# A gated recurrence on one core: the update gate's first four matmuls moved behind the low part of the state, and the tanh moved ahead of the update gate's sigmoid

### What is the reference?

```python
def step(h, x_t):
    fused = jax.nn.sigmoid(jnp.concatenate([x_t, h], axis=-1) @ w_W + w_b)
    hidden_state, output_state = jnp.split(fused, 2, axis=-1)
    memory_state = x_t @ wx_W + wx_b + hidden_state * (h @ wh_W + wh_b)
    h_new = output_state * h + (1.0 - output_state) * jnp.tanh(memory_state)
    return (h_new, h_new)
_, hs = jax.lax.scan(step, h0, jnp.swapaxes(x, 0, 1))
return x + jnp.swapaxes(hs, 0, 1)
```

### Which lines change?

The four matmuls of Z with low weights and high state move from before the wait on the low state to behind the candidate's products. Twelve matmuls instead of 16 stand before that wait. On ScalarE, the tanh and its two waits move ahead of the wait on the update gate's sums and its sigmoid. VectorE now waits for a count of two for each step (both activations raise the semaphore), where it waited for the tanh alone. No instruction is added or taken away apart from that increment.

```diff
--- before.py
+++ after.py
@@ -127,7 +127,7 @@
         candidate_summed = sem("candidate_summed")
         candidate_copied = sem("candidate_copied")
         memory_ready = sem("memory_ready")
-        candidate_ready = sem("candidate_ready")
+        mix_operands = sem("mix_operands")
         unscaled_ready = sem("unscaled_ready")
         y_ready = sem("y_ready")
         y_out = sem("y_out")
@@ -287,16 +287,15 @@
                     nc.scalar.activation(reset_row(par, sg)[:, 0::2], gate_sums(bank_r[par], sg), ACT.Sigmoid, scale=to_one
                                          ).then_inc(memory_operands, 1)
 
-                    act.wait_ge(update_summed, n * BLOCK + (s + 1))
-                    nc.scalar.activation(mix_row[:, 2::MIX], gate_sums(bank_z[par], sg), ACT.Sigmoid,
-                                         scale=to_minus_one)
-
                     if s >= 1:
 
                         act.wait_ge(y_ready, n * BLOCK + s)
                     act.wait_ge(memory_ready, n * BLOCK + (s + 1))
                     nc.scalar.activation(mix_row[:, 1::MIX], memory[:, 1::2], ACT.Tanh, scale=to_one
-                                         ).then_inc(candidate_ready, 1)
+                                         ).then_inc(mix_operands, 1)
+                    act.wait_ge(update_summed, n * BLOCK + (s + 1))
+                    nc.scalar.activation(mix_row[:, 2::MIX], gate_sums(bank_z[par], sg), ACT.Sigmoid,
+                                         scale=to_minus_one).then_inc(mix_operands, 1)
 
                     act.wait_ge(carry_ready, n * BLOCK + (s + 2))
                     nc.scalar.activation(minus_state(new), state(new), ACT.Copy, scale=-1.0)
@@ -381,7 +380,7 @@
                                                  ALU.mult, ALU.add).then_inc(memory_ready, 1)
 
 
-                    dve.wait_ge(candidate_ready, t + (s + 1))
+                    dve.wait_ge(mix_operands, two_a_step)
                     nc.vector.tensor_tensor_scan(highs[:, new, :], mix_row, carry[:, q, :], 0.0,
                                                  ALU.mult, ALU.add).then_inc(high_ready, 1)
                     nc.vector.tensor_tensor_scan(carry[:, new, :], mix_row, carry[:, q, :], 0.0,
@@ -487,11 +486,11 @@
                     state_products(R, 1, high)
                     state_products(R, 0, high)
                     state_products(C, 1, high)
-                    state_products(Z, 1, high)
                     pe.wait_ge(low_ready, t + (s + 1))
                     state_products(R, 0, low).then_inc(reset_summed, 1)
                     state_products(C, 0, high)
                     state_products(C, 0, low).then_inc(memory_operands, 1)
+                    state_products(Z, 1, high)
                     state_products(Z, 0, high)
                     state_products(Z, 0, low).then_inc(update_summed, 1)
 
```

### Where does the old version spend its time?

How to read it: one execution, slowest core, us unless ns; L and a number is a source line. 1 busy time by engine, 2 the same in 40 slices (tenths; PEclk the granted TensorE clock), 3 DMA queues, 4 the chain that set the end, 5 groups by cost and what they waited for, 6 DMA issues and landing times.

```text
span 942.5 us, 55544 instructions
## 1 busy us (share of the span) xinstructions
PE 827.8 (88%) x22854; PEld 746.9 (79%) x22854; DVE 456.7 (48%) x2207; ACT 397.4 (42%) x2185; POOL 234.4 (25%) x1046
## 2 busy tenths in 40 slices
PE   3889889888898888898888888888988888888887
PEld 3888788888888788888888888888888888888886
DVE  5444444444444444444444444444444444444444
ACT  3444444444444444444444444444444444444443
POOL 3222222222222222222222222222222222222222
PEclk9555555555555555555555555555555555555555
DMA  2000000000000000000000000000000000000000
GB/s 87 4 11 11 11 11 3 8 11 11 11 11 0 11 11 11 11 6 6 11 11 11 11 0 11 11 11 11 6 5 11 11 11 11 0 11 11 11 6 6
DMA packets 10233, 10.29 MB, mean 11 GB/s; under 512 B 1264, under 2 KB 9712, under 8 KB 10224
## 3 DMA queue, kind: packets, MB, share of 16 engines
q1 hardware_dynamic: 9936, 10.10, 3.3%
q10 hardware_dynamic: 288, 0.07, 0.0%
HBM read 5.97 MB, written 4.19 MB: 11 GB/s over the span
## 4 chain that ended last, share of the span: by engine, by line
PE 62%; DVE 15%; ACT 14%; issue 8%; DMA 1%; SPq 0%; POOL 0%; ACTq 0%; POOLq 0%; DVEq 0%
PE bank_r L481 26%; PE bank_c L481 18%; PE bank_z L481 17%; DVE highs L385 15%; ACT bank_mix L298 10%; ACT bank_mix L291 4%; DMA wi<-w_input 1%; DVE wi L369 0%; DVE tops L326 0%; PE bank_c L439 0%; PE bank_z L439 0%; PE bank_r L439 0%; SPq L185 0%; ACT wi L270 0%; SPq L176 0%
## 5 line engine op out<-in xcount | busy, mean ns | idle before, releaser
L481 PEld LDWEIGHTS bank_r<-highs,ws 128*128 128x128 f16 x4096 | 149.2, 106 | 176.6 <-DVE highs L385 176.6
L481 PE MATMUL bank_r<-highs,ws 128*128 128x8 f16 x4096 | 192.6, 171 | 96.2 <-DVE highs L385 90.0
L380 DVE TENSOR_TENSOR_SCAN bank_memory<-bank_c,reset_rows 128x32 f32<-128x32 f32 x512 | 118.5, 232 | 306.2 <-ACT reset_rows L287 306.2
L242 POOL TENSOR_TENSOR unscaled<-carry,shrink 128x16 f32<-128x16 f32 x512 | 113.4, 221 | 598.1 <-DVE carry L387 598.1
L481 PE MATMUL bank_c<-highs,ws 128*128 128x8 f16 x4096 | 260.1, 174 | 0.0
L481 PE MATMUL bank_z<-highs,ws 128*128 128x8 f16 x4096 | 253.9, 168 | 0.0
L302 ACT ACTIVATE carry<-carry 128x16 f32<-128x16 f32 x512 | 115.9, 226 | 241.2 <-DVE carry L387 241.2
L385 DVE TENSOR_TENSOR_SCAN highs<-bank_mix,carry 128x48 f16<-128x48 f32 x512 | 131.6, 257 | 152.3 <-ACT bank_mix L298 152.3
L481 PEld LDWEIGHTS bank_z<-highs,ws 128*128 128x128 f16 x4096 | 188.4, 104 | 0.0
L481 PEld LDWEIGHTS bank_c<-highs,ws 128*128 128x128 f16 x4096 | 188.4, 104 | 0.0
L287 ACT ACTIVATE reset_rows<-bank_r 128x16 f32<-128x16 f32 x512 | 95.0, 186 | 165.6 <-PE bank_r L481 162.1
(11 more groups left out here) (69 smaller groups left out, 726.8 us busy)
## 6 DMA issues: line engine op xcount, KB each, us to landing
X<-x SPq DMA_DIRECT2D x33, 128.0 KB, 2.0
y<-X SPq DMA_DIRECT2D x32, 128.0 KB, 1.7
ws<-w_state SPq DMA_DIRECT2D x2, 384.0 KB, 3.7
wi<-w_input SPq DMA_DIRECT2D x2, 384.0 KB, 5.8
bias<-bias ACTq DMA_DIRECT2D x1, 64.0 KB, 4.2
h_sb<-h ACTq DMA_DIRECT2D x1, 8.0 KB, 3.5
```

The lines of the kernel that those rows point to most:

```text
L242: nc.gpsimd.tensor_tensor(unscaled[:, new, :], state(new), state_shrink.broadcast_to([P, G]), ALU.mult).then_inc(unscaled_ready, 1)
L380: nc.vector.tensor_tensor_scan(memory, hidden_row(par, sg), reset_row(par, sg), 0.0, ALU.mult, ALU.add).then_inc(memory_ready, 1)
L481: last = nc.tensor.matmul(step_sums(gate, par, sg, o), weights(ws, part, kc, gate, o), half_columns(half, q, kc), start=False, stop=True, ...
```

### What were the times without the change?

| | |
|---|---|
| median of 3 runs | 944.02 us (943.91 to 944.21) |
| the profiled execution | 944.26 us, span 942.5 us |
| busy share: PE, DVE, ACT, POOL | 88%, 48%, 42%, 25% |
| mean granted TensorE clock | 0.512 of full speed |

### What did the forecast say?

The prediction took a serial chain of 512 steps of 1.80 us, up to the last ScalarE result reaching VectorE's scan, as the bound. Saving 0.045 us in 480 steps, 22 us, gave 922 us, range 911 to 934.

### Did it help?

Run time stayed within half a per cent, up by 0.36%.

The changed kernel takes 947.63 us (median of 7 runs, 947.16 to 947.91) against 944.13 us before (943.91 to 944.78). The ratio is 1.0036 with a 95% interval of 1.0024 to 1.0047, so it is 3.5 us slower, 0.007 us for each of the 512 steps. The forecast was 922 us.

A forecast was written before the change was run, and what follows sets the result against it.

The forecast's parts named there:

- the low state's matmuls start earlier: On TensorE, low state usable at 502.84 instead of 502.91; R's sum, reset sigmoid and memory sum come some 0.07 us sooner.
- the tanh starts 0.51 us after the reset sigmoid: On ScalarE, the tanh no longer held back: 0.51 us after the reset sigmoid against 0.56, so it may start at 503.66.
- the prediction's own sum: Last activation on ScalarE starts at 503.74 instead of 503.78, saving 0.04 to 0.05 us a step; 480 steps times 0.045 us.
- the update sigmoid follows the tanh by 0.08 us: On ScalarE, the update sigmoid starts 0.08 us after the tanh, at 503.74, where the last activation started at 503.78.
- its sums, those of the update gate Z, are ready by then: Z's sums from TensorE end 0.03 us later, at about 503.68 for ScalarE, and are no longer the last input.
- The other side: TensorE restarts slowly, R's low part no sooner than 502.91, sigmoid 0.125 us behind tanh: near 980 us; slower by over 0.2%: 0.06.
- 942 us for the gap alone: On ScalarE, only the spacing from tanh to update sigmoid is 0.125 us: time near 942 us.

### Why was the prediction wrong?

**The main cause.** The tanh did not come sooner when the sigmoid left its place ahead of it, because in the kernel before it was already the memory sum that let it go, through an instruction that only waits: it started 0.34 us after the start of the memory sum before (503.44 to 503.78) and 0.33 us after it in the changed kernel (503.30 to 503.63). The sigmoid's release was only 0.05 us ahead of that (503.65 + 0.08 = 503.73). Now 0.08 us behind the tanh, the sigmoid came onto the chain. With the order of the two activations on ScalarE changed alone the kernel took 982.02 us against 944.27 us, 0.074 us a step more. The earlier matmuls of the low state gave 0.067 us a step back (982.02 to 947.63 us). The difference, 0.007 us a step, is the 3.5 us that were measured.

**That the low state's matmuls start earlier: right.** The prediction had everything up to the memory sum 0.07 us earlier. TensorE began the low part 0.36 instead of 0.42 us after the step's first matmul, and 34.4 us / 512 = 0.067 us a step came from it once the memory sum bounded the step. In the old order of ScalarE the same move was worth 4.9 us (939.33 us), because there the update gate's sums, which it delays by 0.04 us, were then the last to come.

**That the tanh starts 0.51 us after the reset sigmoid: wrong, and the step that failed.** The 0.51 us came from the first step of a block, the only one without the wait for GpSimd's addition (y_ready) ahead of the tanh, and was used for the 480 steps that have it. In the kernel before these took 0.56 us (503.22 to 503.78), and the first step of a block was itself shorter, 1.75 us instead of 1.80. The prediction took the difference, and the gap of 0.13 instead of 0.08 us behind the update sigmoid, for time that ScalarE spends between the two activations, so that it would vanish when the tanh came first. It is the time of a waiting instruction behind the memory sum, and it stayed: 0.56 us after the change. With the y_ready wait taken off the tanh in 448 steps of the changed kernel, 0.48 us was measured (501.41 to 501.89), and the kernel took 917.91 us. The miss of 25.6 us (947.63 - 922) is mostly this: 0.05 us times 480 steps is 24 us. What is left is within the rounding of the readings; the prediction's own sum gave 0.04 us a step (503.78 - 503.74) and it used 0.045, which is 2.4 us over 480 steps.

The forecast gain was in truth the price of the waiting instruction. The kernel before with one wait ahead of the tanh, and nothing else changed, took 921.73 us, close to the 922 us that were forecast for another edit. With one wait in both, the forecast edit was worth 3.8 us (921.73 to 917.91 us).

**Why the waiting instruction costs time.** In the changed kernel's chain 0.02 us pass from the end of the memory sum to that instruction, it takes 0.02 us, and 0.05 us pass until the tanh starts, 0.09 us in all; without it 0.02 us pass from the memory sum to the tanh. The Trainium skill, "Perfetto Trace Analysis", section "Per-engine timelines", says that a sequencer-only instruction holds the sequencer through its wait, so that the next instruction is decoded only afterwards, while an activation waits in a wait queue, already decoded. The trace agrees in the time: 0.07 us more with the instruction on the chain than without it. The decoding itself is in no row of the trace.

**That the update sigmoid follows the tanh by 0.08 us: right** (503.63 to 503.71), and so was that its sums, those of the update gate Z, are ready by then. In the changed kernel TensorE began its next weight loads behind those of Z at 503.41. In the run with only the matmuls moved, where the sigmoid does wait for Z, it starts 0.20 us after that point (502.66 to 502.86). By that, an estimate, ScalarE could have had Z at 503.61, 0.10 us before it took it up at 503.71.

**The other side.** The prediction's slower case was a slow restart of TensorE together with a gap of 0.125 us between the activations. Neither happened: TensorE restarted at once, with the low state done at 502.72 and the first matmul on it at 502.77, and the gap was 0.08 us. (The smaller of its two slower figures, 942 us for the gap alone, does not follow from its sum: 503.66 + 0.125 is 503.785, 0.005 us after the old start, so it should have been some 2 us above the kernel before and not 2 us below.) The kernel became slower by a third way, which was not weighed: the tanh had another input, the memory sum, that let it go no sooner than the sigmoid had.

### What carries over to other kernels?

When two operations on one engine are swapped, ask of the one that moves ahead what else it waits for: if its other input comes at nearly the same time, the swap gains nothing at its front and the full spacing of the other is added behind it. Where an instruction on the chain has two waits, look in the trace for an instruction that only waits ahead of it, even if one of the two was fulfilled long ago; not every pair of waits makes one. Here moving the fulfilled wait to an instruction with slack was worth 22.5 us in the kernel before and 29.7 us in the changed one. And read a gap from steps that have the same waits as those it is used for.

### What was not expected of the hardware?

- A wait that had long been fulfilled cost 0.066 us a step in the changed kernel, where it stood ahead of the tanh together with the wait for the memory sum. The waiting instruction is that of the memory sum, the later of the two in the program; the other order of the two waits was not run. GpSimd's addition had ended at 503.21 us (502.99 + 0.22), 0.42 us before the tanh that waited for it.
- The granted clock hardly touched the pairs of a weight load and a matmul of 8 columns. In the first steps of the kernel before, where the granted clock is 1.0 (2.4 GHz), seven groups of four weight loads take 0.70 us from start to start (21.16 to 21.86); at 0.5 (1.2 GHz) they take 0.75 us (502.70 to 503.45).
- The profiles of the four experimental kernels have no row of the granted clock. Other runs of them have 0.512 to 0.514, at about the same times: the changed order on ScalarE alone took 982.01 and 982.21 us at 0.512, and 981.99 and 982.02 us in the runs without such a row. Their weight loads keep the pace of those at 0.5, so the differences between the kernels are not the clock's: with the matmuls moved alone, the twelve weight loads for Z take 0.32 us (502.34 to 502.66), and in the changed kernel, at 0.5, also 0.32 us (503.09 to 503.41).
